# A graph layer with sorted edges: batches of tiles six apart, stacked means, a second buffer for x's last columns

**Profile.** The page is one execution under the profiler, slowest core; times in us unless marked ns, Lnnn a source line. Parts: engine busy times, 40 slices in busy tenths (PEclk is TensorE's granted clock), DMA queues, the critical chain, the costliest instruction groups (busy, mean ns, idle before and its releaser), DMA issues.

```text
span 857.4 us, 32413 instructions
## 1 busy us (share of the span) xinstructions
PE 785.1 (92%) x11466; PEld 732.2 (85%) x11467; DVE 718.1 (84%) x2347; ACT 490.4 (57%) x998; POOL 411.0 (48%) x403
## 2 busy tenths in 40 slices
PE   4798999999999999999999688989888987999996
PEld 3587888999999999999998578989888986999995
DVE  8799999999999899999993388888888886577785
ACT  1254655656666566656666345555555552687775
POOL 3075765677777767777776020000010000778783
PEclk9999999999999999999999999999999998899999
DMA  9366875668767776777664489999996870011111
GB/s 199 122 196 172 186 195 171 190 194 211 217 190 193 210 214 188 196 210 215 190 189 156 160 261 284 275 285 280 279 277 207 240 226 1 25 49 61 49 61 61
DMA packets 169534, 156.17 MB, mean 182 GB/s; under 512 B 111428, under 2 KB 151493, under 8 KB 169370
## 3 DMA queue, kind: packets, MB, share of 16 engines
q1 hardware_dynamic: 152602, 102.20, 43.7%
q0 software_dynamic: 16896, 53.54, 19.3%
HBM read 95.34 MB, written 60.37 MB: 182 GB/s over the span
## 4 chain that ended last, share of the span: by engine, by line
PE 80%; DVE 11%; DMA 3%; issue 3%; ACT 1%; SPq 1%; ACTq 0%; DVEq 0%; POOL 0%; POOLq 0%
PE ps L797 29%; PE ps L854 22%; PE ps L730 9%; PE ps L906 8%; PE ps L890 5%; DVE perm L1058 3%; DVE onehot L1153 3%; PE ps L784 1%; PE ps L780 1%; DMA where_d<-where 1%; PE ps L721 1%; PE ps L747 1%; DVE attr_buf L973 1%; DVE attr_buf L966 1%; PE ps L778 1%
## 5 line engine op out<-in xcount | busy, mean ns | idle before, releaser
L551 POOL DMA_INDIRECT sorted_rows<-payload,idx x264 | 301.1, 1140 | 160.6 <-ACT payload L599 77.7
L797 PE MATMUL ps<-attr_buf,perm 128*128 128x198 bf16 x3168 | 307.6, 254 | 1.2 <-DVE perm L1058 0.9
L599 ACT CAST payload<-ps 128x792 bf16<-128x792 f32 x264 | 213.8, 831 | 162.2 <-PE ps L797 156.0
L797 PEld LDWEIGHTS ps<-attr_buf,perm 128*128 128x128 bf16 x3168 | 289.1, 96 | 14.1 <-issue 11.8
L1058 DVE TENSOR_SCALAR perm<-place_of,pos 128x512 bf16<-128x512 int16 x792 | 247.5, 370 | 16.7 <-PE ps L797 15.7
L1153 DVE TENSOR_SCALAR onehot<-node_of,sup 128x256 bf16<-128x256 int16 x903 | 197.1, 289 | 57.2 <-DMA sup<-sorted_rows 25.6
L854 PE MATMUL ps<-sup,onehot 128*128 128x65 bf16 x6192 | 201.9, 194 | 32.1 <-DVE onehot L1153 25.2
L854 PEld LDWEIGHTS ps<-sup,onehot 128*128 128x128 bf16 x6192 | 199.4, 98 | 34.8 <-issue 34.8
L655 ACT ACTIVATE apart<-node_of,sup 128x256 bf16<-128x256 int16 x129 | 65.5, 508 | 109.0 <-PE ps L854 103.7
L578 POOL TENSOR_TENSOR h_low<-pre,h_high 128x500 fp32r<-128x500 f32 x50 | 62.2, 1262 | 115.0 <-ACT pre L679 115.0
L730 PE MATMUL ps<-xt,w1x 128*128 128x125 f32 x800 | 100.3, 279 | 4.7 <-ACT xt L604 4.7
(11 more groups left out here) (145 smaller groups left out, 667.4 us busy)
## 6 DMA issues: line engine op xcount, KB each, us to landing
sup<-sorted_rows SPq DMA_DIRECT2D x129, 396.0 KB, 4.1
attr_buf<-in_edge_attr SPq DMA_DIRECT2D x43, 576.0 KB
xs<-in_x SPq DMA_DIRECT2D x10, 560.0 KB
out<-z SPq DMA_DIRECT2D x25, 224.0 KB
x_stage<-in_x SPq DMA_DIRECT2D x47, 112.0 KB
sorted_rows<-payload,idx POOLq DMA_INDIRECT x264
pre<-jump_d SPq DMA_DIRECT2D x1, 1560.0 KB, 10.5
pre<-first_d SPq DMA_DIRECT2D x1, 780.0 KB, 7.3
```

The costliest lines, as they stand in the source:

```text
L551: pool.indirect_dma_start(out=sorted_rows, out_offset=bass.IndirectOffsetOnAxis(ap=idx[:, n:n + 1], axis=0), in_=payload[s][:, :], in_offs ...
L599: nc.scalar.copy(payload[s][:, :].rearrange("p (r w) -> p r w", w=PART), slots_p[s % PSUM_BUFS]).then_inc(s_pay, 1)
L797: last = nc.tensor.matmul(slot_p[s % PSUM_BUFS][r].rearrange("p (h f) -> p h f", f=PLANE), places, parts[:, :, s * BT + t, :, 1], start=(t ...
```

**Old kernel.**

| | us |
|---|---|
| median of 3 runs (lowest, highest) | 859.08 (858.6, 860.06) |
| the profiled execution | 859.13 |
| its span | 857.4 |
| TensorE busy in the span (matmul) | 785.1 |
| VectorE, ScalarE, GpSimd busy | 718.1, 490.4, 411.0 |
| stage 2, 486.00 to 716.70 us: TensorE, VectorE busy of 230.70 | 201.92, 196.34 |
| stage 3, 730 to 842 us: VectorE, ScalarE, GpSimd busy of 112.00 | 83.18, 84.62, 87.67 |

**Computes.**

```python
# x: 6250 x 256, src: 100000 indices, edge_attr: 100000 x 64, u: 64 x 128 (only row 0 is used)
sums   = segment_sum(edge_attr, src, num_segments=6250)
counts = segment_sum(ones(100000), src, num_segments=6250)
agg    = sums / maximum(counts, 1.0)[:, None]
h      = relu(concatenate([x, agg, u[0] broadcast], axis=1) @ W1 + b1)    # 448 -> 512
y      = x + (h @ W2 + b2)                                                # 512 -> 256
out    = (y - mean(y)) / sqrt(var(y) + 1e-5)                              # per row
```

**Change tried.** Five things are changed. A batch takes tiles that lie six apart (s, s+6, s+12) instead of three neighbours, and the bucket matrix is laid out by tile, bucket and batch, so that the three kinds of rank product and the group starts stand in one order. The high and low parts of the means are put side by side ahead of the transpose, so that one product has 128 rows instead of 64; the weights' high part stands there twice, and their low part over zeros. The last columns of x use two buffers in turn. The loads of the first sorted rows no longer wait for the last x column. A column's x products are done in two halves, after batch 1 and after batch 3 of the next chunk, instead of together after batch 5.

```diff
 def rank(c):                                                    # TensorE, stage 1
-    rows = rank_p.rearrange("p (n t) -> p n t", t=BT)
-    hots = in_bucket[:, bass.ds(c * BIN, BIN)].rearrange("p (n t) -> p n t", t=BT)
-    nc.tensor.matmul(rank_p, tri[:, :], in_bucket[:, bass.ds(c * BIN, BIN)], start=True, stop=False)
-    for earlier in range(1, BT):
-        nc.tensor.matmul(rows[:, :, earlier:BT], ones[:, :], hots[:, :, 0:BT - earlier],
+    hots = in_bucket[:, bass.ds(c * BIN, BIN)]
+    nc.tensor.matmul(rank_p, tri[:, :], hots, start=True, stop=False)
+    for t in range(1, BT):
+        nc.tensor.matmul(rank_p[:, t * TILE_BIN:BIN], ones[:, :], hots[:, 0:(BT - t) * TILE_BIN],
                          start=False, stop=False)
-    begin = first_b[0:CHUNKS, :, 0:BUCKETS].rearrange("c s b -> c b s").unsqueeze(3).to_broadcast(
-        [CHUNKS, BUCKETS, CB, BT])
-    nc.tensor.matmul(rank_p.rearrange("p (b s t) -> p b s t", s=CB, t=BT),
-                     group_size[0:CHUNKS, bass.ds(c, 1)].to_broadcast([CHUNKS, P]), begin,
+    begin = first_b[:, :, :].rearrange("c b s -> c (b s)").unsqueeze(1).to_broadcast([P, BT, TILE_BIN])
+    nc.tensor.matmul(rank_p.rearrange("p (t n) -> p t n", t=BT),
+                     group_size[:, bass.ds(c, 1)].to_broadcast([P, P]), begin,
                      start=False, stop=True).then_inc(s_rank_p, 1)
...
 def chunk(c, m, a, ranks=True):                                 # TensorE, stage 1
     pe.wait_ge(s_aux, c + 1)
     for s in range(CB - 2):
         sort_batch(c, a, s)
+        if s == 1:
+            first_layer_x(c + (X_FIRST - 1), parts=range(KH // 2))
+    first_layer_x(c + (X_FIRST - 1), parts=range(KH // 2, KH))
     pe.wait_ge(s_pos, c + 2 if ranks else CHUNKS)
     pe.wait_ge(s_x[a], m * 32 + 32)
     transpose_x(c + X_FIRST, x_stage[a][0:NP, :])
     sort_batch(c, a, CB - 2)
     sort_batch(c, a, CB - 1)
-    first_layer_x(c + X_FIRST)
     if ranks:
+        pe.wait_ge(s_xt, c + (X_FIRST + 1))
         rank(c + 2)
...
-for d in range(CHUNKS, CHUNKS + X_LAST):                        # TensorE, end of stage 1
-    pe.wait_ge(s_x[d % TURN], d // TURN * 32 + 32)
-    transpose_x(d + X_FIRST, x_stage[d % TURN][0:NP, :])
-    first_layer_x(d + X_FIRST)
+pe.wait_ge(s_pay, BATCHES - 2 + PSUM_FREE)
+pe.sem_inc(s_added, SUP_FREE)
+for n in range(X_LAST):
+    d = COLS - X_LAST + n
+    a = (d - X_FIRST) % TURN
+    pe.wait_ge(s_x[a], (d - X_FIRST) // TURN * 32 + 32)
+    transpose_x(d, x_stage[a][0:NP, :], (n + 1) % 2)
+    first_layer_x(d - 1, n % 2, others=min(n, 1))
+first_layer_x(COLS - 1, X_LAST % 2, others=1)
...
-    if s == 0 and x_before:                                     # ScalarE, a chunk of stage 1
-        save_pre(c + (X_FIRST - 1))
     if s == 1 and ahead:
         node_column((a + 1) % TURN, c + 1)
     if s == CB - 3:
         save_xt(c + X_FIRST)
+        save_pre(c + (X_FIRST - 1))
...
-sp.wait_ge(s_pre, COLS + 1)                                     # SyncE, ahead of stage 2
 sp.wait_ge(s_zero_super, 2 * 16)
...
 super_turn(0)
-sp.dma_start(w1e_raw, w1[DIM:DIM + FEAT, :]).then_inc(s_w2, 16)
+sp.wait_ge(s_pre, COLS + 1)
+for half in range(2):
+    sp.dma_start(w1e_raw[half * FEAT:(half + 1) * FEAT, :], w1[DIM:DIM + FEAT, :]).then_inc(s_w2, 16)
...
-hots = in_bucket.rearrange("p (c b t) -> p c b t", b=BUCKETS, t=CT)     # VectorE, start
+hots = in_bucket.rearrange("p (n b s) -> p n b s", b=BUCKETS, s=CB)
 for h in range(0, CHUNKS, HALF_C):
     for b in range(BUCKETS):
-        nc.vector.tensor_scalar(hots[:, h:h + HALF_C, b, :],
-                                bucket.rearrange("p (c t) -> p c t", t=CT)[:, h:h + HALF_C, :], float(b), None,
-                                ALU.is_equal).then_inc(s_bucket, 1)
+        nc.vector.tensor_scalar(hots[:, h * BT:(h + HALF_C) * BT, b, :],
+                                bucket.rearrange("p (n s) -> p n s", s=CB)[:, h * BT:(h + HALF_C) * BT, :],
+                                float(b), None, ALU.is_equal).then_inc(s_bucket, 1)
...
+def plane(a, part, h):                                          # VectorE, splits of stage 1
+    return attr_buf[a][:, part, :, 0:FEAT].rearrange("p (t s) f -> p t s f", s=CB)[
+        :, :, h * HALF_S:(h + 1) * HALF_S, :]
...
-    nc.vector.tensor_reduce(pos[:, bass.ds(c * CT, CT)], rank_p.rearrange("p (b t) -> p t b", b=BUCKETS),
+    nc.vector.tensor_reduce(pos[:, bass.ds(c * CT, CT)].rearrange("p (t s) -> p t s", s=CB), rank_p.rearrange("p (t b s) -> p t s b", b=BUCKETS, s=CB),
                             AX.X, ALU.min).then_inc(s_pos, 1)
...
 def transpose_means(g, b):                                      # TensorE, stage 3
-    pe.wait_ge(s_aggt_lo, g + 1)
+    if g >= 2:
+        pe.wait_ge(s_aggt, g - 1)
+    pe.wait_ge(s_mean_lo, g // 2 + 1)
     for c in range(2):
-        at = (g * 2 + c) * FEAT
-        last = nc.tensor.transpose(aggt_p[b][:, c * NP:(c + 1) * NP], means[0:NP, at:at + FEAT],
-                                   ident[0:NP, 0:NP])
+        both = mean_parts[g // 2 % 2][0:NP, g % 2 * 2 + c, :, :].rearrange("p s f -> p (s f)")
+        last = nc.tensor.transpose(aggt_p[b][:, c * NP:(c + 1) * NP], both.bitcast(F32), ident[0:NP, 0:NP])
...
-        for w_part, part in ((0, 0), (1, 0), (0, 1)):           # TensorE, first_layer_edges
-            last = nc.tensor.matmul(h_p[b][:, at:at + NW], w1er[w_part][:, k * P:(k + 1) * P],
-                                    aggt[b][part][:, :], start=(w_part == part == 0), stop=(part == 1))
+        nc.tensor.matmul(h_p[b][:, at:at + NW], w1er[0][:, k * P:(k + 1) * P], aggt[b][:, :],
+                         start=True, stop=False)
+        last = nc.tensor.matmul(h_p[b][:, at:at + NW], w1er[1][:, k * P:(k + 1) * P], aggt[b][:, :],
+                                start=False, stop=True)
...
-def low_means(g, b):                                            # VectorE, stage 3
-    dve.wait_ge(s_aggt, g + 1)
-    nc.vector.tensor_tensor(aggt[b][1][:, :], aggt_p[b], aggt[b][0][:, :].bitcast(F32),
-                            ALU.subtract).then_inc(s_aggt_lo, 1)
+def split_means(q):
+    b, n = q % 2, min(4, COLS - q * 4)
+    if q >= 2:
+        dve.wait_ge(s_aggt_p, 2 * q - 2 + PAIR)
+    whole = means[0:NP, q * 4 * FEAT:(q * 4 + n) * FEAT].rearrange("p (c f) -> p c f", f=FEAT)
+    high, low = mean_parts[b][0:NP, 0:n, 0, :], mean_parts[b][0:NP, 0:n, 1, :]
+    nc.vector.tensor_copy(high, whole).then_inc(s_mean_hi, 1)
+    dve.wait_ge(s_mean_hi, q + 1)
+    nc.vector.tensor_tensor(low, whole, high.bitcast(F32), ALU.subtract).then_inc(s_mean_lo, 1)
...
+def step(g):
+    if g % 2 == 0 and 2 * (g // 2 + 2) < STEPS:
+        split_means(g // 2 + 2)
+    moments(g, g % 2, g // 2 * 2)
+    if g + 2 < STEPS:
+        hidden_sum(g + 2, g % 2)
+    finish_norm(g, g % 2)
```

More of the change, by code:

```diff
@@ L41 @@
 BATCHES = CHUNKS * CB
-HALF_T = CT // 2
+HALF_S = CB // 2
 HALF_C = CHUNKS // 2
@@ L54 @@
 GROW = SLOTS * PART
-SUPERS = (-(-(FULL + 1) // BT) * MOST_GROUPS + BUCKETS * (P - 1)) // P
+LAST_EDGES = [sum(P if t < FULL - (CHUNKS - 1) * CT else PART_ROWS if t == FULL - (CHUNKS - 1) * CT else 0
+                  for t in range(s, CT, CB)) for s in range(CB)]
+MOST_ROWS = (CHUNKS - 1) * CB * MOST_GROUPS + sum((n + BUCKETS * (GROUP - 1)) // GROUP for n in LAST_EDGES)
+SUPERS = (MOST_ROWS + BUCKETS * (P - 1)) // P
 SUPER_PAIRS = -(-SUPERS // 2)
@@ L78 @@
 BIN = BUCKETS * CT
+TILE_BIN = BUCKETS * CB
 BANK_COLS = 512 // ROW
@@ L152, in build @@
         w1x = edge_sb("w1x", [P, KX, HID])
-        xt = edge_sb("xt", [P, KX, NP])
+        xt = [edge_sb(f"xt{a}", [P, KX, NP]) for a in range(2)]
         u_col = edge_sb("u_col", [P, 1])
@@ L187, in build @@
         running = edge_sb("running", [P, CB, E1])
-        first_b = edge_sb("first_b", [P, CB, E1], BF16)
+        first_b = edge_sb("first_b", [P, BUCKETS, CB], BF16)
         first_u = edge_sb("first_u", [P, CB, E1], U8)
@@ L244, in build @@
         w2r = [sb(f"w2_{part}", [P, KH * DIM], F32R) for part in ("high", "low")]
-        w1er = [sb(f"w1e_{part}", [FEAT, HID], F32R) for part in ("high", "low")]
-        w1e_raw = sb("w1e_raw", [FEAT, HID])[:, :]
+        w1er = [sb(f"w1e_{part}", [P, HID], F32R) for part in ("high", "low")]
+        w1e_raw = sb("w1e_raw", [P, HID])[:, :]
         h_ctx = ExitStack()
@@ L253, in build @@
         means = sb("means", [P, COLS * FEAT])
-        aggt = [[sb(f"aggt{b}_{part}", [FEAT, NW], F32R) for part in ("high", "low")] for b in range(2)]
+        mean_parts = [sb(f"mean_parts{b}", [P, 2 * 2, 2, FEAT], F32R) for b in range(2)]
+        aggt = [sb(f"aggt{b}", [P, NW], F32R) for b in range(2)]
         h_r = [[sb(f"h{b}_{part}", [P, KH * NW], F32R) for part in ("high", "low")] for b in range(2)]
@@ L270, in build @@
                    for a in range(PSUM_BUFS)]
-        xt_p = bank(6, KX * NP)
+        xt_p = [bank(6, KX * NP), bank(0, KX * NP)]
         rank_p = bank(6, BIN)
         bias_p = bank(5, KH)
-        pre_p = bank(7, KH * NP)
```

(127 more changed lines are left out.)

12 lines of the change are left out of this document (5 added, 7 removed).

**Predicted.** TensorE was taken to set the pace in two of three stages. Savings of 9 (changeover), 9.5 (sorting) and 10.5 us (output) make 29, less about 1 for the bucket comparisons: 831 us, range 822 to 843.

**After the run.** The edit saved 3.5% of the run time.

The changed kernel takes 829.93 us (median of 8 runs, 828.54 to 830.77) against 860.01 us (median of 8, 858.6 to 861.65): ratio 0.9649, 95% interval 0.9639 to 0.966. The profiled execution's span fell from 857.4 to 827.8 us.

| | before, us | after, us | shorter by |
|---|---|---|---|
| start to the end of the last sort products | 467.1 | 453.8 | 13.3 |
| from there to the first table product | 19.3 | 11.5 | 7.8 |
| the first table turn | 19.8 | 20.2 | -0.4 |
| the rest of the table stage | 210.6 | 210.8 | -0.2 |
| from there to the end | 140.7 | 131.6 | 9.1 |

A forecast was written before the change was run, and what follows sets the result against it.

The forecast's parts named there:

- Sorting: 0.30 us less per chunk: Sorting stage: all three rank products in order at 0.19 us each, 0.30 us less per chunk, 9 to 10 us.
- Halving the x products moves work and removes none: Sorting stage: doing a column's x products in two halves moves work without removing any.
- Earlier chunks gain little: Sorting stage before about 149 us: chunks there wait for VectorE and transfers and gain little.
- VectorE is the next limit and leaves just enough room: Sorting stage: VectorE, busy 297.56 of 329.30 us, is the next limit after TensorE and leaves just enough room.
- Slower, since VectorE's regrouped operations cost 0.9 us more per chunk: Slower case, chance 0.04: splits and minimum cost 0.9 us more, VectorE sets the chunk at about 10.1 us; 868 us.
- the comparisons in runs of 6 cost about 1 us: 50 bucket comparisons written in runs of 6 instead of 18 cost about 1 us.
- Changeover: minus 8 us: Between sorting and table stage: two buffers and earlier row loads remove most of TensorE's idle 8.8 us, minus 8.
- First table turn: minus 1 to 2 us: First turn of the table stage: another 1 to 2 us less, as its rows will already be there.
- Output: 0.36 us less per step, 9 us, and 1 to 2 at its start: Output stage: 25 steps at 0.36 us less give 9 us, and 1 to 2 more from the earlier start.
- Eight products instead of twelve were to save 0.46 us: Output stage: stacking leaves 8 of 12 first-layer products, minus 0.46 us per step at 0.116 each.
- VectorE's split and GpSimd were to take back 0.1: Output stage: VectorE's split in every second step and GpSimd's nearly full step give back about 0.1 us.

**Why the prediction was right, and where its steps were off.**

The forecast was 831 us, with a range from 822 to 843; 829.93 was measured. What did most is the sorting stage and there the new order and rows of the products that rank the edges: with their old layout put back alone the kernel took 846.24 us, 16.3 more than the changed one. That the sum came out within about 1 us is partly luck. The sorting, with the comparisons ahead of it, gave 13.3 us where 8 were forecast, and everything behind it 16.3 where 20 were.

*Sorting: 0.30 us less per chunk by putting the rank products in order, 9 to 10 us in all. Mis-sized: 13.3 us.* A chunk lost 0.41 us, not 0.30 (9.57 to 9.16). The prediction read each product's own price and missed what the last of them, the product of the group starts, did to its neighbours. It worked on 44 rows, and the change also gave it 128, with zeros in the new ones. With 44 rows put back alone, in the new order, the chunk took 0.21 us more and the kernel 835.79 us: TensorE's weight loads before and after that product stood idle for 0.18 and 0.20 us, the product took 0.29 us instead of 0.19, and the 24 sort products behind it took 2.29 us instead of 2.19. The Trainium skill (TensorE: Matmul & The Clock Gate, LDWEIGHTS) states that a weight load takes as long with few rows as with 128; the trace agrees, 0.09 us with 44 rows and 0.10 with 128, so it is the waiting that costs, not the load.

So of the 0.41 us the two products with the matrix of ones gave 0.13 by their order (0.32 to 0.19), the rows of the group starts 0.21, and what is left, 0.07, falls to the order of the group starts (0.36 us on 44 rows out of order, 0.29 in order). These shares are differences of single parts and need not add up exactly: read with a step of 25 elements, on 128 rows, that product alone took 0.77 us instead of 0.19 and the kernel 848.52 us. The Trainium skill (SBUF — State Buffer, Door 1: The DMA port swizzle) states that a read which crosses to a new line of 16 bytes at each access pays a penalty; a step of 25 two-byte elements does so each time, and the 0.77 us agree.

*Halving the x products moves work and removes none.* Right: with the products of a column together again the kernel took 830.42 us and the chunk 9.16 us. *Earlier chunks gain little.* Right: the twelfth chunk's transposes started at 158.7 us against 159.1 before. *VectorE is the next limit and leaves just enough room.* Right: 292.53 us busy of 314.50, and TensorE still sets the chunk.

*Slower, since VectorE's regrouped operations cost 0.9 us more per chunk; and the comparisons in runs of 6 cost about 1 us.* Neither came: a split took 0.75 us before and after, a minimum 0.61 against 0.62, and the 50 comparisons 8.70 us against 8.69. The 10.1 us per chunk of the slower case does not follow from VectorE's share either: 297.56 of 329.30 us are 8.65 us in a chunk of 9.57, and 0.9 more would make 9.55.

*Changeover: minus 8 us.* Right: 7.8 us, 11.5 in place of 19.3, and both parts carry it. With the old wait ahead of the row loads put back the stretch grew by 2.9 us and the kernel took 834.86 us; with one buffer for the last columns of x it grew by 4.9 us and the kernel took 834.76. What limits it now is the scatter's last transfer, then the row load and the one-hot matrices.

*First table turn: minus 1 to 2 us, since its rows will already be there. Failed:* it took 20.2 us, before 19.8. The rows were there, but no row load is on the chain of this turn, before or after. GpSimd splits the second stage's weights in it in both kernels, and one VectorE operation of 0.28 us then lasted 3.61 us before and 3.66 after. With the weights loaded eleven turns later the first turn fell to 16.3 us, and the turn that took the split in grew to 23.5; why the first one still takes 2.4 us more than the usual 13.87 stays open. The Trainium skill (SBUF — State Buffer, Who interferes with whom) states that VectorE in its two-port modes and GpSimd shut each other out of shared ports for whole instructions; the trace fits this, though no run here tells the ports from another clash between the two engines.

*Output: 0.36 us less per step, 9 us, and 1 to 2 at its start. Near in the sum, off in its terms.* The stage became 9.1 us shorter. About 3.4 of them came at its start, from the end of the table to the fourth pair of transposes (18.5 us before, 15.1 after). TensorE had fewer products there, and after its wait for the means it stood at the lower clock of 1.2 GHz for less of the stretch (granted clock 0.63 on the mean before, 0.77 after).

A step lost 0.28 us (4.83 to 4.55). Eight products instead of twelve were to save 0.46 us; the first layer on the chain went from 1.59 to 0.95 us, 0.64 less. Part of the difference lies where the second layer's products follow: before, with 64 rows giving way to 128, its first two started 0.21 and 0.22 us after the product ahead, and 0.12 each in the changed kernel, in steps where they wait for nothing; no run isolates this. VectorE's split and GpSimd were to take back 0.1; about 0.4 was taken back, since steps without a split lasted 4.0 to 4.3 us, 0.5 to 0.8 less than before. By the trace most of it lies in every second step, the one with the split, which lasts 4.7 to 5.2 us. The rest is a wait that the prediction does not have: a buffer of output rows is filled again only when its store has landed, 9 us round for two steps. With a third buffer the step fell to 4.47 us and the kernel to 826.85 us.

**What to carry to other kernels.**

Where matmuls follow one another closely, read the gaps of the weight loads as well as the length of the matmuls: a product on few rows between full ones can cost as much beside itself as in itself, and filling its rows with zeros may be free. Order what a matmul reads and writes before you count columns. When you make the bounding engine faster, look for the ring that closes next (here a store that must land before its buffer is filled again), and give it a buffer.

**What the runs showed of the hardware that was not expected.**

- A bf16 product of 450 columns on 44 rows between products on 128 rows: 0.29 us instead of 0.19, and 0.10 more for the products behind it.
- The same product reading one two-byte element in every 25: 0.77 us instead of 0.19.
- A VectorE comparison of 0.28 us that lasted 3.66 us while GpSimd worked, and 7.06 us where GpSimd's work went on for longer; in the turn without GpSimd work the longest of 56 took 0.289.
